# Sums of time steps in a state-space stage: a triangular product on TensorE, or a scan on VectorE

### What is the reference?

```python
def segsum_exp(a):
    """exp(segsum(a)): out[..., i, j] = exp(sum_{k=j+1..i} a[..., k]) for i>=j else 0."""
    T = a.shape[-1]
    m1 = jnp.tril(jnp.ones((T, T), bool), -1)
    s = jnp.cumsum(jnp.where(m1, a[..., :, None], 0.0), axis=-2)
    m0 = jnp.tril(jnp.ones((T, T), bool))
    return jnp.where(m0, jnp.exp(jnp.where(m0, s, 0.0)), 0.0)
...
A_cs = jnp.cumsum(A, axis=-1)
Lmat = segsum_exp(A)
Y_diag = jnp.einsum('bcln,bcsn,bhcls,bcshp->bclhp', C, B, Lmat, x)
...
a: A * dt, with dt = softplus(...) per token and head; A = -exp(A_log)
```

### Which lines change?

The decays of all tokens are turned once (4 transposes) and stored to DRAM, a row of 128 tokens for each sequence, chunk, direction and head. For each step a DMA writes the 8 rows that it needs to all 128 partitions (512 KB). VectorE makes the sums in one `tensor_tensor_scan` over 1024 elements: each element is max(previous + a, floor), where `floor` is 0 up to and on the diagonal, so that the sum starts there anew, and -10000 behind it. The second direction runs backwards. ScalarE takes one exponential of 1024 in place. The multiply of `L` by `Gm` moves from VectorE to GpSimd, which makes no `am` any more. `L` has 3 buffers, `Gm` 2, and three scans stand ahead of the rest of a sequence on VectorE.

```diff
 def time_steps(...):
+            def _(pe):
+                pe.wait_ge(a_ready, 1)
+                for q in range(NT // PER):
+                    mm = nc.tensor.transpose(psA[:, q], a[:, q * PER:(q + 1) * PER, :].rearrange("p t n -> p (t n)"), C.ident[:])
+                mm.then_inc(a_turned, 1)
...
+                dve.wait_ge(a_turned, 1)
+                v.tensor_copy(aT[:], psA[:]).then_inc(aT_ready, 1)
...
+                sp.dma_start(a_rows_d.rearrange("(q p) t -> p q t", p=P), aT[:]).then_inc(a_stored, 16)
+                sp.wait_ge(a_stored, 16)
 def mamba(...):
+    NA, NL = 4, 3
+    FLOOR = -10000.0
...
+        am = s.sb("am", [P, NA, 1 + NH * P + 1])
+        floor = s.sb("floor", [P, 2, NH, P])
+        L = s.sb("L", [P, NL, NH, P])
+        Gm = s.sb("Gm", [P, 2, 2, P])
...
+                def decay_rows(v):
+                    i, u = divmod(v, U)
+                    if v >= NA:
+                        sp.wait_ge(summed_up, v - NA + 1)
+                    row = ((i * CPB + u // 2) * 2 + u % 2) * NH
+                    sp.dma_start(am[:, v % NA, 1:1 + NH * P],
+                                 a_rows_d[row:row + NH, :].rearrange("h t -> (h t)").unsqueeze(0).to_broadcast([P, NH * P])
+                                 ).then_inc(am_in[v % NA], 16)
                 for i in range(BATCH):
...
                     sp.dma_start(xT[:], ...).then_inc(xT_in, 16)
+                    if i == 0:
+                        for u in range(NA):
+                            decay_rows(u)
...
                     sp.dma_start(x[:], ...).then_inc(x_in, 16)
+                    for u in range(NA, U + NA):
+                        if i * U + u < BATCH * U:
+                            decay_rows(i * U + u)
 TensorE, step u:
-                        pe.wait_ge(am_ready, i * U + u + 1)
-                        pe.wait_ge(seg_exped, (i * U + u) * 2)
-                        for hf in range(2):
-                            nc.tensor.matmul(psS[hf][:], tri[1 - d][:], am[:, u % NA, 4 * hf:4 * hf + 4],
-                                             start=True, stop=True).then_inc(seg_ready, 1)
 ScalarE, step u:
-                        for hf in range(2):
-                            act.wait_ge(seg_ready, (i * U + u) * 2 + hf + 1)
-                            nc.scalar.activation(L[:, u % 2, 4 * hf:4 * hf + 4], psS[hf][:], ACT.Exp).then_inc(seg_exped, 1)
+                        act.wait_ge(summed_up, i * U + u + 1)
+                        nc.scalar.activation(L[:, u % NL], L[:, u % NL], ACT.Exp).then_inc(seg_exped, 1)
 GpSimd:
+                nc.gpsimd.memset(floor[:], FLOOR).then_inc(floored, 1)
+                pool.wait_ge(floored, 1)
+                nc.gpsimd.affine_select(out=floor[:, 0], ...).then_inc(floored, 1)
+                nc.gpsimd.affine_select(out=floor[:, 1], ...).then_inc(floored, 1)
...
-                        nc.gpsimd.tensor_tensor(am[:, u % NA], tri[d][:].unsqueeze(1).to_broadcast([P, NH, P]),
-                                                ab[:, d, t].unsqueeze(2).to_broadcast([P, NH, P]), ALU.mult).then_inc(am_ready, 1)
+                        pool.wait_ge(seg_exped, i * U + u + 1)
+                        pool.wait_ge(gm_ready, i * CPB + t + 1)
+                        nc.gpsimd.tensor_tensor(L[:, u % NL], L[:, u % NL], Gm[:, t % 2, d].unsqueeze(1).to_broadcast([P, NH, P]), ALU.mult).then_inc(L_ready, 1)
 VectorE:
+                    def sums_of(u):
+                        t, d = u // 2, u % 2
+                        if u >= NL:
+                            dve.wait_ge(diag_used, i * U + u + 1 - NL)
+                        else:
+                            dve.wait_ge(diag_used, i * U)
+                        dve.wait_ge(am_in[u % NA], (i * (U // NA) + u // NA + 1) * 16)
+                        at = 0 if d == 0 else 2
+                        back = -1 if d else 1
+                        v.tensor_tensor_scan(L[:, u % NL].rearrange("p h t -> p (h t)")[:, ::back],
+                                             am[:, u % NA, at:at + NH * P][:, ::back],
+                                             floor[:, d].rearrange("p h t -> p (h t)")[:, ::back], 0.0,
+                                             ALU.add, ALU.max).then_inc(summed_up, 1)
+                    for u in range(NL):
+                        sums_of(u)
...
-                        v.tensor_tensor(L[:, u % 2], L[:, u % 2], Gm[:, d].unsqueeze(1).to_broadcast([P, NH, P]), ALU.mult).then_inc(L_ready, 1)
...
                     for u in range(1, U + 1):
-                        if 1 < u < U:
-                            decays(u)
-                        if u >= 1:
-                            count = off(u - 1, count)
+                        if u % 2 == 0 and 4 <= u < U:
+                            masked(u // 2)
+                        count = off(u - 1, count)
                         if u >= 2 and u % 2 == 0:
                             finish(u // 2 - 1)
+                        if u + NL - 1 < U:
+                            sums_of(u + NL - 1)
```

More of the change, by code:

```diff
@@ L511, in route, with time_steps @@
     return Scatter(xn_all, out.slot, xs_d, rows, first_layer)
-def time_steps(nc, C, logits, dt_bias_bc, a_log_bc, dt, a):
+def time_steps(nc, C, logits, dt_bias_bc, a_log_bc, dt, a, a_rows_d):
     N2 = 2 * NH
@@ L534, in time_steps @@
         chain = s.sem("chain")
+        a_ready = s.sem("a_ready")
+        a_turned = s.sem("a_turned")
+        aT_ready = s.sem("aT_ready")
+        a_stored = s.sem("a_stored")
+        PER = P // N2
+        aT = s.sb("aT", [P, NT // PER, P])
+        psA = s.psum("psA", [P, NT // PER, P])
         with nc.Block() as block:
@@ L539, in _ @@
                 sp.dma_start(neg_a[:], a_log_bc).then_inc(loaded, 16)
+                sp.wait_ge(aT_ready, 1)
+                sp.dma_start(a_rows_d.rearrange("(q p) t -> p q t", p=P), aT[:]).then_inc(a_stored, 16)
+                sp.wait_ge(a_stored, 16)
+            @block.tensor
+            def _(pe):
[3 more added lines that the diff above has]
+                mm.then_inc(a_turned, 1)
             @block.scalar
@@ L571, in _, with mamba @@
                 c.step(v.scalar_tensor_tensor(out=dt[:], in0=raw[:], scalar=0.0, in1=d[:], op0=ALU.max, op1=ALU.add))
[L572 to L578, removed]
+                v.scalar_tensor_tensor(out=a[:], in0=dt[:], scalar=-1.0,
+                                       in1=neg_a[:].unsqueeze(1).to_broadcast([P, NT, N2]),
+                                       op0=ALU.mult, op1=ALU.mult).then_inc(a_ready, 1)
+                dve.wait_ge(a_turned, 1)
+                v.tensor_copy(aT[:], psA[:]).then_inc(aT_ready, 1)
+def mamba(nc, C, xT_d, x_d, w, dt, a, a_rows_d, out_d, scatter):
     Z_AT = 0
@@ L595, in mamba @@
     U = 2 * CPB
-    NA = 4
+    NA, NL = 4, 3
+    FLOOR = -10000.0
     with Space(nc, "mamba") as s:
@@ L622, in mamba @@
         scaled = s.sb("scaled", [P, 2, DI])
-        am = s.sb("am", [P, NA, NH, P])
-        L = s.sb("L", [P, 2, NH, P])
-        Gm = s.sb("Gm", [P, 2, P])
+        am = s.sb("am", [P, NA, 1 + NH * P + 1])
+        floor = s.sb("floor", [P, 2, NH, P])
+        L = s.sb("L", [P, NL, NH, P])
+        Gm = s.sb("Gm", [P, 2, 2, P])
         xdt = s.sb("xdt", [P, 2, DI])
@@ L672, in mamba @@
         state_ready = s.sem("state_ready")
-        am_ready = s.sem("am_ready")
-        seg_ready = s.sem("seg_ready")
+        am_in = [s.sem(f"am_in{k}") for k in range(NA)]
+        floored = s.sem("floored")
+        summed_up = s.sem("summed_up")
         seg_exped = s.sem("seg_exped")
@@ L724, in _ @@
                 sp.dma_start(d_col[:], w["d_col"]).then_inc(weights_in, 16)
+                sp.wait_ge(padded, 1)
+                def decay_rows(v):
[6 more added lines that the diff above has]
+                                 ).then_inc(am_in[v % NA], 16)
                 for i in range(BATCH):
@@ L751, in conv @@
                     if n < 2:
-                        pe.wait_ge(seg_exped, i * U * 2)
+                        pe.wait_ge(conv_done, i * CT)
                     elif n < 4:
@@ L827, in grow, with products @@
                             nc.tensor.matmul(psO[d][:], Bl[:, d, t], xdd[:, d], start=True, stop=True).then_inc(grown, 1)
[L829 to L839, removed]
-                        pe.wait_ge(am_ready, i * U + u + 1)
-                        pe.wait_ge(seg_exped, (i * U + u) * 2)
-                        for hf in range(2):
-                            nc.tensor.matmul(psS[hf][:], tri[1 - d][:], am[:, u % NA, 4 * hf:4 * hf + 4],
-                                             start=True, stop=True).then_inc(seg_ready, 1)
+                    def products(t):
+                        pe.wait_ge(fd_ready, i + 1)
+                        pe.wait_ge(gm_ready, i * CPB + t)
+                        for e in range(2):
+                            lo = t * P + (0 if e == 0 else 2)
```

(54 more changed lines are left out.)

### Where does the old version spend its time?

The page is one execution under the profiler, slowest core; times in us unless marked ns, Lnnn a source line. Parts: engine busy times, 40 slices in busy tenths (PEclk is TensorE's granted clock), DMA queues, the critical chain, the costliest instruction groups (busy, mean ns, idle before and its releaser), DMA issues. The chain is left out here.

```text
span 2627.2 us, 39912 instructions
## 1 busy us (share of the span) xinstructions
PE 2159.2 (82%) x13102; PEld 1364.9 (52%) x13103; DVE 1459.9 (56%) x2786; ACT 1105.3 (42%) x2366; POOL 735.7 (28%) x579
## 2 busy tenths in 40 slices
PE   4299999999999699999436969991898898899898
PEld 4156655665565466666332436660455555555555
DVE  3465665665666321122343420002999899999996
ACT  1134234334424111111001431110888788788777
POOL 1282552553355220000426400003212303312410
PEclk9999999999999899999658989995899998999999
DMA  4410000000000360100664442219525724724700
GB/s 160 175 57 24 7 17 24 16 8 24 21 3 16 136 244 28 32 28 26 205 241 139 123 145 96 96 56 126 60 43 62 100 45 50 89 46 45 90 26 9
DMA packets 142623, 192.98 MB, mean 73 GB/s; under 512 B 14228, under 2 KB 118780, under 8 KB 141984
## 3 DMA queue, kind: packets, MB, share of 16 engines
q1 hardware_dynamic: 126384, 149.88, 26.0%
q0 software_dynamic: 16112, 41.47, 5.0%
HBM read 124.42 MB, written 67.90 MB: 73 GB/s over the span
## 5 line engine op out<-in xcount | busy, mean ns | idle before, releaser
L1960 ACT ACTIVATE att_prob<-att_scores,att_shift 128x512 f32<-128x512 f32 x512 | 379.3, 741 | 100.6 <-DVE att_shift L2015 100.6
L2007 DVE CUSTOM_DVE_ANT_0 att_scores<-att_scores,att_decay 128x512 f32<-128x512 f32 x512 | 390.2, 790 | 0.0
L1894 PE MATMUL att_psT<-ident,att_prob 128*128 128x128 f32 x2048 | 343.8, 292 | 38.7 <-ACT att_spread L1975 27.6
L1998 DVE TENSOR_SCALAR att_scores<-att_psS 128x1024 f32<-128x1024 f32 x256 | 311.7, 1218 | 51.6 <-PE att_psS L1884 49.9
L1968 ACT COPY att_pT<-att_psT 128x512 f32<-128x512 f32 x512 | 302.4, 591 | 80.2 <-PE att_psT L1894 74.8
L1894 PEld LDWEIGHTS att_psT<-ident,att_prob 128*128 128x128 f32 x2048 | 226.8, 145 | 139.0 <-issue 91.8
L1910 PE MATMUL att_psO<-att_pT,v_all 128*32 128x128 f32 x4096 | 224.9, 291 | 11.1 <-issue 9.9
L1884 PE MATMUL att_psS<-att_ks,att_qs 128*128 128x512 bf16 x512 | 161.2, 398 | 81.4 <-DMA att_ks<-k_parts 51.6
L984 ACT ACTIVATE mamba_L<-mamba_psS 128x512 f32<-128x512 f32 x128 | 76.5, 597 | 305.4 <-PE mamba_psS L844 305.4
L1862 POOL TENSOR_TENSOR att_got<-att_got,weight 128x1024 f32<-128x1024 f32 x16 | 34.6, 2184 | 547.3 <-DMA att_xn<-xn 547.3
L1284 PE MATMUL ffn_psH<-ffn_w,ffn_xT 128*128 x312 | 146.6, 614 | 40.3 <-ACT ffn_xT L1331 28.5
(11 more groups left out here) (250 smaller groups left out, 3839.9 us busy)
## 6 DMA issues: line engine op xcount, KB each, us to landing
ffn_w<-in_w POOLq DMA_DIRECT2D x16, 1024.0 KB, 7.1
att_qs<-q_parts SPq DMA_DIRECT2D x64, 256.0 KB, 18.7
att_ks<-k_parts SPq DMA_DIRECT2D x64, 256.0 KB, 19.6
xn_all<-norm_xn SPq DMA_DIRECT2D x16, 512.0 KB, 3.0
xnT<-norm_xT SPq DMA_DIRECT2D x16, 512.0 KB, 3.2
ffn_w<-in_inter SPq DMA_DIRECT2D x7, 1024.0 KB, 7.6
ffn_w<-in_outer SPq DMA_DIRECT2D x7, 1024.0 KB, 10.7
q_parts<-proj_parts SPq DMA_DIRECT2D x8, 768.0 KB, 3.8
```

Of the source, the lines that this page charges most:

```text
L1894: mm = nc.tensor.transpose(ps[:, k * P:(k + 1) * P], prob[:, n % NP, k * P:(k + 1) * P], C.ident[:])
L1960: nc.scalar.activation(prob[:, n % NP], scores[:, n % NCL], ACT.Exp, bias=shift[:, q % 2, j:j + 1], accum_out=total[:, g % 2, t, j:j + 1]) ...
L1998: v.tensor_scalar(scores[:, at:at + 2], psS[p % 2][:], -CLAMP, CLAMP, ALU.max, ALU.min).then_inc(clipped, 1)
L2007: v.tensor_tensor_reduce(scores[:, n % NCL], scores[:, n % NCL], decay[:, t], 1.0, -2.0 * CLAMP, ALU.mult, ALU.max, top[:, q % 2, j:j + 1] ...
```

### How fast was the old version?

| | before |
|---|---|
| time, median of 3 runs | 2632.13 us (2630.57 to 2638.66) |
| the profiled execution: its own time | 2628.97 us |
| the profiled execution: span in the trace | 2627.2 us |
| TensorE busy over the span | 2159.2 us (82%) |
| VectorE busy | 1459.9 us (56%) |
| ScalarE busy | 1105.3 us (42%) |
| GpSimd busy | 735.7 us (28%) |
| state-space stage | from about 118 us to about 885 us of the span |

### Faster or slower?

Slower: a run takes 1.1% more time than it did.

The kernel became slower: 2662.47 us (median of 8 runs, 2657.58 to 2666.01) against 2631.35 us (8 runs of the kernel before beside it), 31.1 us more. The ratio is 1.0113, with a 95% interval of 1.0098 to 1.0127.

The account below looks back on a forecast made before the run. TensorE bounds the loop before; afterwards GpSimd's and VectorE's shared SBUF access, 14.4 us per pair against 13.0. Losing 12 us over the sequences plus 5 us set-up gives 2632 + 17 = 2649 us, 8 in 10 between 2592 and 2700.

Parts of the forecast that it names:

- the sum of GpSimd's and VectorE's accesses: State-space loop: GpSimd's about 7.5 us per pair, VectorE's y sums and two scans add up, 14.4 us against 13.0.
- the scan costs 2.4 us, two passes: VectorE's scan in each step: estimated at two passes over 128x1024, 2.4 us, since each element waits for the one before.
- The way to the other side: State-space loop: scan costs one pass, a pair falls to 12 us, 2590 us in all; chance of faster 0.30.
- the multiply costs 1.89 us on GpSimd: GpSimd in the loop: each multiply of L by Gm holds it 1.89 us, two per pair of steps.
- a steady pair of steps takes 14.4 us: State-space loop: GpSimd's and VectorE's times in a steady pair add to 14.4 us, against a mean of 13.0 before.
- 1.5 us lost per sequence: Each sequence's loop: five of eight scans fall inside, last pairs win some back; 1.5 us lost each, 12 us in all.
- 5 us once for turning the decays and filling the floor: Set-up: turning and storing the decays and filling the floor adds about 5 us once.

### Why was the prediction right, and which sizes were off?

The main cause of the 31 us is the move of the multiply of `L` by `Gm` from VectorE to GpSimd. With the multiply put back on VectorE and all else kept the kernel took 2613.2 us, 49 us less than the changed kernel and 17 us less than the one before in the runs beside it (2630.2). The replacement of the triangular product by the scan is a gain; the move turned it into a loss.

What makes the move dear is the length of the multiply there. It takes 2.33 us on GpSimd at best, against 1.20 on VectorE, and while it runs VectorE's operations on two SBUF operands wait, as GpSimd's wait for the scans. With half the multiply on GpSimd (1.26 us at best) the kernel took 2610.1 us, so it is not the place in GpSimd's order that costs. With the scan's second operand taken from one constant column in PSUM, and TensorE kept at work so that its clock stayed up, it took 2621.2 us against 2649.4 us with the operand in SBUF: 28 us for that sharing. (Without the restarts of the sum such a kernel makes other numbers; a usable form was not tried.) The effects overlap and are not to be added.

The Trainium skill says the same of the shared access (SBUF — State Buffer, section "SBUF: two separate sides"): an operation of VectorE with two SBUF inputs and a GpSimd operation that reads SBUF shut each other out for the whole instruction. The runs agree: a GpSimd product of 512 columns took 2.52 us beside a scan with both operands in SBUF, and 1.03 us beside one with its second operand in PSUM.

Point by point:

- Forecast: slower by 17 us, because the sum of GpSimd's and VectorE's accesses replaces TensorE as the limit. Measured: slower by 31 us, nearly twice as much, and by that mechanism. TensorE was relieved (between 300 and 400 us of the span its busy time fell from 92.4 to 86.4 us, part of it at the low clock), and the stage took longer all the same.
- Forecast: the scan costs 2.4 us, two passes. Measured: 2.28 us undisturbed. The way to the other side, a scan at the price of one pass, fell with that. The Trainium skill's sentence on the scan's half throughput (DVE: opcode table, instruction layouts, handler registers and perf-mode slots, section 6) agrees: 1024 elements took 2.28 us, the one-pass multiply of the same size 1.23.
- Forecast: the multiply costs 1.89 us on GpSimd, the time of the masked product that it replaced. This is the term mis-sized where the loss was made: it took 2.33 us at best and 2.51 on average (the old product 2.13). The old product read two broadcast operands, the new one reads `L` in full; that this is why was not tried. How steep this term is, the half multiply shows: 1.1 us less per step are 52 us less per kernel, about 0.7 us for each us taken off the 64 operations (2.51 to 1.38 us on average, 72 us in all).
- Forecast: a steady pair of steps takes 14.4 us. Measured: 14.0 us between the fifth and the seventh scan in five of the eight sequences, 14.5 in two, 13.1 in one. The sum came out, with some luck in its terms: with the multiply at 2.33 us and the scan at 2.28 it would be about 15 us. Part of the rest is that operations overlap a little: an `xdt` that started inside a scan ended 0.83 us after it, though it takes 1.04 alone.
- Forecast: 1.5 us lost per sequence in the steps and the waits. Measured: 1.8 in the steps (from the first diagonal product of a sequence to the last, over eight sequences 343.0 us instead of 328.8), and none in the waits for the first `L` of the later sequences. That 1.8 lies so near 1.5 is in part luck. The forecast put the loss into the steady pairs and let the last ones win some back. By TensorE's diagonal groups the first pair lost 1.9 us (12.0 instead of 10.1), behind the wait for the first `L` and at the low clock, and the last 1.6 to 2.0 in seven sequences (6.2 to 6.6 instead of 4.6), while the two in the middle took 24.2 to 26.3 us instead of 26.4.
- Not in the forecast: TensorE's clock. In the fifth sequence it waited 3.2 us for the first `L`, and for the next 13.7 us its granted clock was 0.50, the lower of its two levels, 1.2 GHz, with the diagonal groups at 3.5 instead of 1.9 us; in the other sequences that stretch was 17.1 us (five) or 23.9 us (two). In three of seven sequences the stretch from the steps to the next sequence's also took some 3 us longer, with 6.8 us of it at the low clock. With idle work that held the clock, the kernel took 2649.4 us, 13 us less, with 11.5 us more for TensorE to do per sequence; the clock's own toll is therefore at least about 13 us. It is not the main cause: with the multiply back on VectorE the clock was 0.91 over the stage and with half of it on GpSimd 0.88, hardly above the changed kernel's 0.86, and they took 49 and 52 us less. With unneeded products holding the clock at both placements, the steps of the eight sequences took 339.4 us with the multiply on GpSimd and 318.3 us with it on VectorE.
- Forecast: 5 us once for turning the decays and filling the floor. Measured: the first `fd` is 3.2 us late, but the first steps start 7.4 us late (187.3 against 179.9). GpSimd begins its scatter 7.4 us later, 4.0 of it by the later start of the stage and 3.4 by the floor and its masks, and the first three scans hold up the scatter's indirect DMAs: three of them take 2.69, 1.87 and 1.88 us beside the scans, where they took 0.97 before. (A fourth takes 2.08 beside the multiply that makes `near`, as one did before, 2.24.) With the scan's second operand in PSUM those beside the scans took 0.98 us, and the first steps came at 183.3 us; with the floor filled in the stage before they came at 183.9.

### What carries over to other kernels?

When work moves from the fullest engine to two that share a way to SBUF, add up what each holds it for. Here that sum, 14.4 us for a pair of steps, was near what the loop then took (13.1 to 14.5), though VectorE had been busy 62% of the loop's time before and GpSimd 44%. Price an operation on its new engine from a row with the same operands, not the same size alone, and ask whether one operand can come from PSUM. A relieved TensorE that waits for a few microseconds may come back at half its clock, so part of a gain goes there, and a wait at the head of a loop costs more than its length. Work that keeps TensorE busy pays only where it fills a gap.

### What did the runs show of the hardware?

- `tensor_tensor_scan` over 128 x 1024 in f32 took 2.28 us with both operands in SBUF and 2.27 with the second from one repeated column in PSUM, so that operand costs it nothing there. With the PSUM operand GpSimd's SBUF operations ran beside it at their own 1.03 us.
- Scans with both operands in SBUF delay indirect DMAs that GpSimd issues: 1.87 to 2.69 us each instead of 0.97. Beside scans with the second operand in PSUM they took 0.98. A multiply of two SBUF operands, of 2048 columns, delays them too: 2.24 us before, 2.08 after.
- Giving TensorE unneeded work raised its granted clock from 0.86 to 0.96 (220 to 860 us) and made one kernel 13 us faster. In the one with the multiply on VectorE it raised it from 0.91 to 0.97 and cost 21 us, nearly all of it ahead of the first diagonal group, where TensorE had no wait to fill.
